# Mask-up products on four quarters of the rows in place of two halves, and the token weights spread by transfers in place of matmuls

## The chip, the cores and the metric

The kernel runs on the 8 cores of one Trainium2 chip. Each core computes 1024 tokens (`TW`): core c takes batch row c // 2 and half c % 2 of its 2048 positions. The cores exchange nothing. The metric is the device time of the slowest core in microseconds, and the median of several executions counts.

## The reference

One layer. First a recurrent block, then a layer norm, a mixture of experts and a second layer norm.

```python
left  = gelu(x @ Wl + bl)
right = rg_lru(conv4(x @ Wr + br))            # a scan over the positions, gates by Wa and Wi
x = layernorm(x + (left * right) @ Wo + bo)

scores = softmax(x @ gate_weight.T)           # 64 scores of a token, the 6 largest are kept
soft   = softmax(flat masked where 0, axis=k) # flat is (T, F=8, K=8): 8 weights for each of 8 experts
def _fused_linear(x, W, qa, qb, scale, w):    # low-rank terms weighted by the 8 token weights w
    return x @ W.T + scale * einsum('tkh,tk->th', einsum('tkr,khr->tkh', einsum('th,krh->tkr', x, qa), qb), w)
def expert(muW, ..., w):
    xe = x + w @ muW.T                        # mask-up: (T, 8) @ (8, 2048)
    return _fused_linear(silu(_fused_linear(xe, gate...)) * _fused_linear(xe, up...), down...)
y = sum over f of expert_f(x, soft[:, f]) * scalar[:, f] + shared(x)
x = layernorm(x + y)
```

The mask-up has an inner dimension of only K = 8: for each expert the 8 weights of a token are multiplied with an 8 x 2048 matrix and added to x.

## The kernel before

Work is laid out by hand as one program per engine, with semaphores between them. Activations lie transposed in SBUF: `X` holds 16 blocks (`KD`) of 128 features x 1024 tokens, `XE` is the same for an expert's input. PSUM has 8 banks of 128 x 512 f32 (`SUB` = 512 tokens, index h = 0 or 1). Weights stream through a ring in SBUF (`RINGT`), loaded by POOL (GpSimd) as DMA issues: `load` waits until the place in the ring was read, then issues (L674).

The order of the expert part: two passes for the shared experts (e_ = 0, 1), then eight routed experts (e_ = 2 to 9, f = e_ - 2). Each pass has gate and up products (`gate_up` L440 for the shared, `gate_up_routed` L452 for the routed, with the low-rank products L461), then `down` in 16 steps (`st`), each with 22 matmuls of 128 rows (L531), and in routed passes two low-rank products L540 on 64 rows each. At step 0 of a routed `down` stands the first half of the low-rank term (`low_rank`, L566, shape 128 rows x 64 columns). The last expert has its own order (`down_tiles`). The adds of the results into `Y` are VectorE's (L1092, L1095).

The next expert (`nxt`) is prepared within `down`:

- gating, in the first shared pass, gives `SOFTC`: 64 rows (8 experts x 8 weights) x 1024 tokens, bf16, written in tiles of 128 tokens (L1200).
- `spread(nxt)` at step 2: two matmuls (L497), 64 rows, with a 0/1 matrix from `CBF`, copy the 8 rows of the expert from `SOFTC` to all 128 partitions, each row 8 times, for both halves of 64 partitions. ScalarE copies the two banks into `W128` (L926), after the AWD semaphore says that the expert before has finished with it.
- `mask_up(nxt, i)` at steps 4 to 11: the matrix lies in `MUT`, with its 8 rows at every eighth partition and zeros between, the first 1024 features in the upper 64 partitions and the others in the lower 64. Four products (L511) of 64 rows and 512 tokens, as two pairs on the two halves of the rows (r = 0, 1), into banks 4, 5, 6 and 7. VectorE adds each to the block of `x` and writes `XE` (L1152).
- `MUT` is loaded by POOL with one transfer (L737, `mu`), at m = 4 of the gate and up products of the expert before.

`W128` has two other readers, both on VectorE: L1107 multiplies the first low-rank product (`qa`, TensorE's L626) with it into `AW`, ahead of which the L461 products can't run, and L1126 does the same for `down` into `AWD`.

SyncE issues four loads at the start (L785), then the loads of `Y` (L792), and at the end the stores of the output. Between them it does nothing. At the start TensorE works on chunks of x and weights as they land (semaphores XS0 to XS4).

Of the kernel before, what the change touches and what calls it, by code (L numbers as in the profile page):

```python
# [18 lines left out]
TW, SUB = 1024, 512  # L19
# [12 lines left out]
def weight_pieces(ins):  # L32
# [42 lines left out]
    for f in range(NF):  # L75
        if ins is None:
            qa = da = qp = qd = mt = None
        else:
            qa = tiles(np.concatenate([gqa[f].reshape(64, D), uqa[f].reshape(64, D)]).T, 0, KD, 0, 128)
            da = tiles(dqa[f].reshape(64, II).T, 0, KI, 0, 64)  # L80
            qp = np.concatenate([q[f].transpose(0, 2, 1).reshape(64, II) for q in (gqb, uqb)])
            qd = dqb[f].transpose(0, 2, 1).reshape(64, D)
            mt = mu[f].T.reshape(8, 2, TW).transpose(1, 0, 2).reshape(16, TW)
        yield ("qa", f), 128, KD * 128, qa
        yield ("dqa", f), 128, KI * 64, da
        yield ("qbp", f), 128, II, qp
        yield ("qbd", f), 64, D, qd
        yield ("mu", f), 16, TW, mt

# [30 lines left out]
def host_cbf():  # L120

    c = np.zeros((128, 1152 + 64), np.float32)
    c[:, 0:128] = np.eye(128)
    for f in range(NF):
        for j in range(128):
            c[f * 8 + ((j % 64) // 8), 128 + f * 128 + j] = 1.0
    c[0, 1152:1216] = 1.0
    return c.astype(bfd)
# [50 lines left out]
class Core:  # L179
# [3 lines left out]
        "BNS MV NMR X1D YN GATE SCT_P SCT_D AWD GUT "  # L183
        "APREP TAP0 AEXP E2X BLN BETA LNV RSTD X1A GEXP W128"
    ).split()
# [36 lines left out]
    def declare(self):  # L222
        nc = self.nc

        def dram(n, s, d=F32, kind="ExternalInput"):
            return nc.dram_tensor(n, s, d, kind=kind).ap()

        self.d_ws = dram("wstream", [self.total])
        self.d_xt = dram("xt", [D, 2 * TW])
        self.d_xn = dram("xn", [TW, D])  # L230
        self.d_vec = dram("vecs", [128, 272])
        self.d_cbf = dram("cbf", [128, 1216], BF16)
        self.d_inv = dram("invm", [1, 64], I32)
        self.d_hmask = dram("hmask", [128, 1])
        self.d_bo = dram("bo", [1, D])
        self.d_gus = dram("gus", [NF, 2, II])
        self.d_dsc = dram("dsc", [NF, D])
        self.d_out = dram("out", [TW, D], F32, "ExternalOutput")

    def alloc(self, cx):  # L240
# [9 lines left out]
        self.SM = sb("SM", [128, 2432], F32)  # L250
        self.CBF = sb("CBF", [128, 1216], BF16)
        self.VEC = sb("VEC", [128, 272], F32)
# [7 lines left out]
        self.AWD = sb("AWDT", [128, SUB], BF16)  # L260
        self.MUT = sb("MUT", [128, TW], BF16)
        self.TT = sb("TT", [128, 3 * SUB], BF16)
# [39 lines left out]
    def prog_tensor(self, e):  # L302
# [79 lines left out]
        for ci in range(KH):  # L382
# [4 lines left out]
            for k in range(KD):  # L387
                for h in range(2):
                    i = wr_mm(ps, base, k, h)
            i.then_inc(rdy[b], 1)  # L390

        e.matmul(group(("inv",), 0)[0:64, 0:64], self.CBF[0:1, 1152:1216], self.INVB[:],
                 start=True, stop=True).then_inc(rdy[0], 1)
# [96 lines left out]

        def spread(f):

            if f == 0:
                evacuated(("gt", 7))
            for h in range(2):
                key = ("w128", f, h)
                e.matmul(group(key, 6 + h), self.CBF[0:64, sl(128 + f * 128, 128)], self.SOFTC[:, sl(h * SUB, SUB)],  # L497
                         start=True, stop=True).then_inc(rdy[6 + h], 1)

        def mask_up(f, i):  # L500

            for j in range(2):
                m, h = divmod(2 * i + j, 2)
                if i == 0 and j == 0:
                    evacuated(("w128", f, 0))
                    evacuated(("w128", f, 1))
                    e.wait_ge(s["MU"], 16 * (f + 1))
                for r in range(2):
                    key = ("mu", f, m + 8 * r, h)
                    b = 4 + 2 * j + r  # L510
                    e.matmul(group(key, b), self.MUT[sl(64 * r, 64), sl(m * 128, 128)],  # L511
                             self.W128[sl(64 * r, 64), sl(h * SUB, SUB)], start=True, stop=True).then_inc(rdy[b], 1)

        def down(e_):
# [28 lines left out]
            for st in range(16):  # L543
# [9 lines left out]
                if nxt < NF and nxt >= 0:  # L553
                    if st == 2:
                        spread(nxt)
                    if 4 <= st < 12:
                        mask_up(nxt, st - 4)
# [90 lines left out]
    def prog_gpsimd(self, g):  # L648
# [83 lines left out]
        def mu(f):  # L732
            if f:
                filled(("mu", f - 1, 15, 1))
            else:
                g.wait_ge(s["PREP"], 4)
            g.dma_start(out=self.MUT[0:128:8, :], in_=source(("mu", f))).then_inc(s["MU"], 16)  # L737

# [42 lines left out]
    def prog_sync(self, q):  # L781
# [7 lines left out]
        for t in range(8):  # L789
            b, n = self.fill["wl", 2 * t]  # L790
            q.wait_ge(self.rdy[b], n)
            q.dma_start(out=self.Y[:, sl(t * D, D)], in_=self.d_xn[sl(t * 128, 128), :]).then_inc(s["XN%d" % t], 16)  # L792
        for t in range(8):
            for h, name in enumerate(("X1A", "X1D")):
# [7 lines left out]
    def prog_scalar(self, a):  # L802
# [10 lines left out]
        a.activation(VEC[:, 216:236], VEC[:, 216:236], AF.Ln, bias=1.0, scale=1.0).then_inc(s["APREP"], 1)  # L813
        a.wait_ge(s["PREP"], 6)

# [96 lines left out]
        for e_ in range(2 + NF):  # L912
            for i in range(2 * KI):
                silu(x, *self.seq[x])
                x += 1
                if e_ == 0:
                    for u in TRANSPOSED.get(8 + i, ()):
                        x1t_low(u)
                    gating(i - 4)
            f = e_ - 1  # L920
            if 0 <= f < NF:
                for h in range(2):
                    ps, fin = full(("w128", f, h))
                    if f and h == 0:
                        a.wait_ge(s["AWD"], 2 * f)
                    a.activation(self.W128[:, sl(h * SUB, SUB)], ps, AF.Identity).then_inc(fin, 1)  # L926
        for t in range(8):
# [4 lines left out]
    def prog_vector(self, v):  # L932
# [14 lines left out]
        v.memset(HST[:, 81:82], LN_EPS).then_inc(s["PREP"], 1)  # L947
        v.memset(self.MUT[:], 0.0).then_inc(s["PREP"], 1)
        v.wait_ge(s["APREP"], 2)
        v.tensor_scalar(VEC[:, 236:256], VEC[:, 216:236], -16.0, None, ALU.mult).then_inc(s["PREP"], 1)  # L950
        v.wait_ge(s["PREP"], 5)
        v.tensor_scalar(VEC[:, 216:236], VEC[:, 216:236], -8.0, None, ALU.mult).then_inc(s["PREP"], 1)
# [146 lines left out]
        for e_ in range(2 + NF):  # L1099
            f, nxt = e_ - 2, e_ - 1  # L1100
            if f >= 0:
                for h in range(2):
                    ps, fin = full(("qa", f, h))
                    if h == 0:
                        read(("w128", f, 0))
                        read(("w128", f, 1))
                    v.tensor_mul(self.AW[:, sl(h * SUB, SUB)], ps, self.W128[:, sl(h * SUB, SUB)]).then_inc(fin, 1)  # L1107
# [33 lines left out]
            for st in range(16):  # L1141
# [3 lines left out]
                if 0 <= nxt < NF and 4 <= st < 12:  # L1145
                    for j in range(2):
                        m, h = divmod(2 * (st - 4) + j, 2)
                        for r in range(2):
                            k = m + 8 * r
                            ps, fin = full(("mu", nxt, k, h))  # L1150
                            c = sl(h * SUB, SUB)
                            v.tensor_add(self.XE[k][:, c], ps, self.x1t(k, h * SUB, SUB)).then_inc(fin, 1)  # L1152
                if 0 <= nxt < NF and st == 14:
# [114 lines left out]
```

## Time and profile before

| what | us |
|---|---|
| median of 3 runs | 3832.3 (3831.7 to 4063.31) |
| the profiled execution, its device time | 3831.88 |
| its span on the slowest core (core 5) | 3830.3 |
| spans of the eight cores | 3817.2 to 3830.3 |
| busy: TensorE, VectorE, ScalarE | 3774.8, 1101.7, 674.9 |

The span runs from the first to the last instruction of the slowest core; the device time has 1.6 us more around it. Busy time of TensorE counts a matmul from its start to its modelled end, so that matmuls which overlap are summed together in a group's busy time; how far apart they start is seen in the timeline. The rows read from the views have a section of their own below.

### The profile page before, as it was taken

The numbers are of one execution on the slowest core, as the hardware profiler recorded it, in microseconds if no ns is written. First come the engines' busy times: TensorE is split into PE (matmuls) and PEld (weight loads), VectorE is DVE, ScalarE is ACT, GpSimd is POOL, SyncE is SP. The second block draws the span as 40 slices with busy tenths as digits, with TensorE's granted clock in tenths as the row PEclk, the third lists the DMA queues.
The fourth block names the chain that finished last, engine by engine and source line by source line (L and its number), as shares of the span: only waits on it lengthen the run. The fifth ranks groups of instructions, "written<-read, shape, count | busy, mean of one in ns | idle before, by whom it ended". The sixth has DMA issues, their size and how long they took to land.

```text
span 3830.3 us, 44907 instructions; the slowest of 8 cores (3817.2 to 3830.3 us)
## 1 busy us (share of the span) xinstructions
PE 3774.8 (99%) x17913; PEld 1655.9 (43%) x17913; DVE 1101.7 (29%) x1528; ACT 674.9 (18%) x761; POOL 296.2 (8%) x557
## 2 busy tenths in 40 slices
PE   7999999999999999999999999999999999999999
PEld 3444444444444444444444444444444444444443
DVE  2633345333322332123141140231411402313115
ACT  1355543555310320000000000000000000000001
POOL 1000000000000000100000001000000000000100
PEclk9999999999999999999999999999999999999999
DMA  9474444444652434534435344444353444444642
GB/s 131 72 117 76 76 84 70 78 78 76 123 132 56 81 62 82 91 62 81 79 71 90 71 80 81 76 77 78 73 91 67 83 80 72 78 80 75 108 85 90
DMA packets 85515, 317.26 MB, mean 83 GB/s; under 512 B 9410, under 2 KB 13122, under 8 KB 84162
## 3 DMA queue, kind: packets, MB, share of 16 engines
q0 software_dynamic: 81424, 297.18, 44.8%
q1 hardware_dynamic: 3890, 17.23, 1.3%
q8 instruction: 148, 2.42, 0.3%
q14 instruction: 53, 0.43, 0.0%
HBM read 602.07 MB, written 8.39 MB: 159 GB/s over the span
## 4 chain that ended last, share of the span: by engine, by line
PE 96%; DMA 3%; DVE 1%; issue 1%; ACT 0%; POOL 0%; DVEq 0%; another core or an unknown queue 0%; ACTq 0%; POOLq 0%
PE PS L452 32%; PE PS L531 18%; PE PS L379 17%; PE PS L339 10%; PE PS L440 7%; PE PS L398 3%; DMA RINGT<-wstream 3%; PE PS L588 2%; PE PS L626 1%; PE PS L461 1%; PE PS L540 1%; PE PS L511 1%; PE PS L566 1%; PE PS L593 0%; DVE Y L1095 0%
## 5 line engine op out<-in xcount | busy, mean ns | idle before, releaser
L452 PE MATMUL PS<-B,RINGT 128*128 128x512 bf16 x5632 | 1230.7, 379 | 0.0
L452 PEld LDWEIGHTS PS<-B,RINGT 128*128 128x128 bf16 x5632 | 544.5, 98 | 679.6 <-issue 33.9
L531 PE MATMUL PS<-RINGT,B 128*128 128x512 bf16 x3168 | 705.0, 379 | 5.5 <-DVE Y L1095 5.5
L379 PE MATMUL PS<-Y,RINGT 128*128 128x512 bf16 x3200 | 692.8, 380 | 2.2 <-DMA RINGT<-wstream 2.2
L1073 DVE TENSOR_TENSOR B<-PS,TT 128x512 bf16<-128x512 f32 x220 | 145.1, 687 | 1381.7 <-ACT TT L894 1166.8
L674 POOL DMA_DIRECT2D RINGT<-wstream x467 | 248.3, 532 | 3391.7 <-PE PS L461 1156.1
L894 ACT ACTIVATE TT<-PS 128x512 bf16<-128x512 f32 x220 | 121.8, 595 | 2058.7 <-PE PS L461 1793.6
L379 PEld LDWEIGHTS PS<-Y,RINGT 128*128 128x128 bf16 x3200 | 313.5, 98 | 381.2 <-issue 4.8
L531 PEld LDWEIGHTS PS<-RINGT,B 128*128 128x128 bf16 x3168 | 300.1, 98 | 396.6 <-issue 51.5
L339 PE MATMUL PS<-X,RINGT 128*128 128x512 bf16 x1920 | 419.0, 381 | 28.2 <-DMA RINGT<-wstream 28.2
L440 PE MATMUL PS<-X,RINGT 128*128 128x512 bf16 x1408 | 307.4, 379 | 1.2 <-DVE X L1051 1.1
L339 PEld LDWEIGHTS PS<-X,RINGT 128*128 128x128 bf16 x1920 | 188.2, 98 | 258.2 <-issue 34.9
L1095 DVE SCALAR_TENSOR_TENSOR Y<-PS,SCAL,Y 128x512 f32<-128x512 f32 x256 | 181.1, 746 | 306.2 <-PE PS L540 281.5
L440 PEld LDWEIGHTS PS<-X,RINGT 128*128 128x128 bf16 x1408 | 136.3, 98 | 163.6 <-issue 1.4
L1152 DVE TENSOR_TENSOR B<-PS,X 128x512 bf16<-128x512 f32 x256 | 158.2, 679 | 0.0
L398 PE MATMUL PS<-RINGT,B 128*128 128x512 bf16 x640 | 142.2, 385 | 4.3 <-DVE PBF L1055 2.7
L398 PEld LDWEIGHTS PS<-RINGT,B 128*128 128x128 bf16 x640 | 63.0, 99 | 81.8 <-issue 9.7
L982 DVE TENSOR_TENSOR Y<-Y 128x1024 f32<-128x1024 f32 x20 | 24.5, 1225 | 163.7 <-ACT Y L837 163.7
L970 DVE SCALAR_TENSOR_TENSOR B<-SM,VEC,B 128x1024 f32<-128x1024 f32 x40 | 51.4, 1284 | 70.2 <-ACT B L826 70.2
L1092 DVE TENSOR_TENSOR Y<-PS,Y 128x512 f32<-128x512 f32 x64 | 44.3, 692 | 94.1 <-PE PS L531 94.1
L982 DVE TENSOR_TENSOR B<-B,Y 128x1024 f32<-128x1024 f32 x20 | 24.5, 1225 | 159.6 <-ACT B L837 159.6
L823 ACT ACTIVATE SM<-PS,VEC 128x1024 f32<-128x1024 f32 x40 | 44.3, 1109 | 140.8 <-PE PS L339 140.8
(128 smaller groups left out, 1503.7 us busy)
## 6 DMA issues: line engine op xcount, KB each, us to landing
RINGT<-wstream POOLq DMA_DIRECT2D x307, 512.0 KB, 6.5
RINGT<-wstream POOLq DMA_DIRECT2D x118, 640.0 KB, 6.0
RINGT<-wstream POOLq DMA_DIRECT2D x38, 768.0 KB, 7.3
Y<-xn SPq DMA_DIRECT2D x8, 1024.0 KB, 6.1
out<-Y SPq DMA_DIRECT2D x16, 512.0 KB, 3.7
X<-xt POOLq DMA_DIRECT2D x6, 1024.0 KB, 25.1
SM<-wstream POOLq DMA_DIRECT2D x16, 256.0 KB, 9.3
SM<-dsc POOLq DMA_DIRECT2D x16, 256.0 KB, 8.7
```

What stands on the lines that cost most here:

```text
L339: return e.matmul(ps[:, sl(h * SUB, SUB)], RT[:, sl(base + k * 128, 128)], self.x1t(k, h * SUB, SUB), start=(k == 0), stop=(k == KD - 1))
L379: i = e.matmul(ps[:, sl(h * SUB, SUB)], RT[:, sl(base + k * 128, 128)], U[k][:, sl(h * SUB, SUB)], start=(k == 0), stop=(k == KH - 1))
L398: return e.matmul(ps, self.RT[k][:, sl(t * 128, 128)], RT[:, sl(base + (k - j) * SUB, SUB)], start=(k == 0), stop=(k == KH - 1))
L440: i = e.matmul(ps, RT[:, sl(base + k * 128, 128)], src[k][:, sl(h * SUB, SUB)], start=(k == 0), stop=(k == KD - 1))
L452: e.matmul(ps, RT[:, sl(base + k * 128, 128)], self.XE[k][:, sl(h * SUB, SUB)], start=(k == 0), stop=False)
L531: i = e.matmul(ps, self.GU[k][:, sl(t * 128, 128)], RT[:, sl(base + (k - j) * SUB, SUB)], start=(k == 0), stop=(k == KI - 1 and not routed))
L588: e.matmul(ps, self.GU[k][:, sl(t * 128, 128)], w, start=(k == 0), stop=False)
L674: g.dma_start(out=self.RINGT[:, sl(ring.base[k], ring.size[k])], in_=source(src)).then_inc(self.rg[r], 16)
L894: a.activation(self.TT[:, sl((x % 3) * SUB, SUB)], ps, AF.Silu).then_inc(fin, 1)
L1073: v.tensor_mul(self.GU[m][:, sl(h * SUB, SUB)], ps, self.TT[:, sl((x % 3) * SUB, SUB)]).then_inc(fin, 1)
L1095: v.scalar_tensor_tensor(self.y(t, n), ps, self.SCAL[:, c:c + 1], self.y(t, n), ALU.mult, ALU.add).then_inc(fin, 1)
L1152: v.tensor_add(self.XE[k][:, c], ps, self.x1t(k, h * SUB, SUB)).then_inc(fin, 1)
```

## The change

- `MUT` is laid out for quarters: four strips of 512 features, strip r at partitions 32r to 32r + 7, with zeros in 32r + 8 to 32r + 31. POOL fills it with four transfers of 8 rows in place of one of 16.
- A new tile `W8` holds the expert's 8 rows of `SOFTC` at partitions 32r to 32r + 7 of each quarter, zeros between. SyncE fills it with four transfers from SBUF to SBUF.
- `mask_up` issues four products of 32 rows, one on each quarter, into banks 4 to 7. There are as many products as before (4 per step, 8 steps). The order of the blocks changes: k = 4r + c.
- `spread` is gone, with ScalarE's copies. `W128` is filled by SyncE with 16 transfers from SBUF to SBUF for an expert, each of 8 rows of `SOFTC` to every eighth partition of a half. VectorE waits for them ahead of L1107 (semaphore W128D).
- `CBF` loses the 0/1 matrices: 192 columns in place of 1216.
- VectorE's prologue has one memset more (`W8`) and a smaller one (`MUT`), and the counts on PREP move by one.

```diff
-            mt = mu[f].T.reshape(8, 2, TW).transpose(1, 0, 2).reshape(16, TW)
+            mt = mu[f].T.reshape(8, 4, SUB).transpose(1, 0, 2).reshape(32, SUB)
...
-        self.CBF = sb("CBF", [128, 1216], BF16)
+        self.CBF = sb("CBF", [128, 192], BF16)
-        self.MUT = sb("MUT", [128, TW], BF16)
+        self.MUT = sb("MUT", [128, SUB], BF16)
+        self.W8 = sb("W8", [128, TW], BF16)
...
-        def spread(f):
-
-            if f == 0:
-                evacuated(("gt", 7))
-            for h in range(2):
-                key = ("w128", f, h)
-                e.matmul(group(key, 6 + h), self.CBF[0:64, sl(128 + f * 128, 128)], self.SOFTC[:, sl(h * SUB, SUB)],
-                         start=True, stop=True).then_inc(rdy[6 + h], 1)
-
         def mask_up(f, i):
 
-            for j in range(2):
-                m, h = divmod(2 * i + j, 2)
-                if i == 0 and j == 0:
-                    evacuated(("w128", f, 0))
-                    evacuated(("w128", f, 1))
-                    e.wait_ge(s["MU"], 16 * (f + 1))
-                for r in range(2):
-                    key = ("mu", f, m + 8 * r, h)
-                    b = 4 + 2 * j + r
-                    e.matmul(group(key, b), self.MUT[sl(64 * r, 64), sl(m * 128, 128)],
-                             self.W128[sl(64 * r, 64), sl(h * SUB, SUB)], start=True, stop=True).then_inc(rdy[b], 1)
+            c, h = divmod(i, 2)
+            if i == 0:
+                e.wait_ge(s["W8"], 64 * (f + 1))
+                e.wait_ge(s["MU"], 64 * (f + 1))
+            for r in range(4):
+                b = 4 + r
+                e.matmul(group(("mu", f, 4 * r + c, h), b), self.MUT[sl(32 * r, 32), sl(c * 128, 128)],
+                         self.W8[sl(32 * r, 32), sl(h * SUB, SUB)], start=True, stop=True).then_inc(rdy[b], 1)
...
-                    if st == 2:
-                        spread(nxt)
...
-                g.wait_ge(s["PREP"], 4)
-            g.dma_start(out=self.MUT[0:128:8, :], in_=source(("mu", f))).then_inc(s["MU"], 16)
+                g.wait_ge(s["PREP"], 5)
+            for r in range(4):
+                g.dma_start(out=self.MUT[sl(32 * r, 8), :], in_=source(("mu", f))[sl(8 * r, 8), :]).then_inc(s["MU"], 16)
...
+        b, n = self.fill["gt", 7]
+        q.wait_ge(self.done[b], n)
+        for f in range(NF):
+            if f:
+                b, n = self.fill["mu", f - 1, 15, 1]
+                q.wait_ge(self.rdy[b], n)
+            else:
+                q.wait_ge(s["PREP"], 5)
+            for r in range(4):
+                q.dma_start(out=self.W8[sl(32 * r, 8), :], in_=self.SOFTC[sl(f * 8, 8), :]).then_inc(s["W8"], 16)
+            if f:
+                q.wait_ge(s["AWD"], 2 * f)
+            for j in range(2):
+                for r in range(8):
+                    q.dma_start(out=self.W128[64 * j + r:64 * j + 64:8, :], in_=self.SOFTC[sl(f * 8, 8), :]).then_inc(
+                        s["W128D"], 16)
...
-            f = e_ - 1
-            if 0 <= f < NF:
-                for h in range(2):
-                    ps, fin = full(("w128", f, h))
-                    if f and h == 0:
-                        a.wait_ge(s["AWD"], 2 * f)
-                    a.activation(self.W128[:, sl(h * SUB, SUB)], ps, AF.Identity).then_inc(fin, 1)
...
         v.memset(self.MUT[:], 0.0).then_inc(s["PREP"], 1)
+        v.memset(self.W8[:], 0.0).then_inc(s["PREP"], 1)
...
                     if h == 0:
-                        read(("w128", f, 0))
-                        read(("w128", f, 1))
+                        v.wait_ge(s["W128D"], 256 * (f + 1))
...
-                    for j in range(2):
-                        m, h = divmod(2 * (st - 4) + j, 2)
-                        for r in range(2):
-                            k = m + 8 * r
-                            ps, fin = full(("mu", nxt, k, h))
-                            c = sl(h * SUB, SUB)
-                            v.tensor_add(self.XE[k][:, c], ps, self.x1t(k, h * SUB, SUB)).then_inc(fin, 1)
+                    m, h = divmod(st - 4, 2)
+                    for r in range(4):
+                        k = m + 4 * r
+                        ps, fin = full(("mu", nxt, k, h))
+                        c = sl(h * SUB, SUB)
+                        v.tensor_add(self.XE[k][:, c], ps, self.x1t(k, h * SUB, SUB)).then_inc(fin, 1)
```

## Rows read from the trace of the kernel before

**Rows 1.** The page: span, and busy us (share) xinstructions of each engine

```profile
span 3830.3 us, 44907 instructions; the slowest of 8 cores (3817.2 to 3830.3 us)
...
PE 3774.8 (99%) x17913; PEld 1655.9 (43%) x17913; DVE 1101.7 (29%) x1528; ACT 674.9 (18%) x761; POOL 296.2 (8%) x557
```

**Rows 2.** TensorE's waits: line <- releaser: us, times, longest (first two of nine rows)

```profile
PE PS L339 <- DMA RINGT<-wstream: 28.2, 6, 13.6
PE PS L531 <- DVE Y L1095: 5.5, 7, 0.8
```

**Rows 3.** Lines by form, TensorE: xcount | busy us, mean ns

```profile
L511 PE MATMUL PS<-W128T,MUT 64*128 64x512 bf16 x256 | 38.2, 377 | 0.0
```

**Rows 4.** TensorE's timeline, first routed `down`: start us, us, engine line, xcount

```profile
1957.12 0.39 PE L540 MATMUL PS<-SM,AWDT 64*128 64x512 bf16 x2
...
1957.87 4.92 PE L531 MATMUL PS<-RINGT,B 128*128 128x512 bf16 x22
1962.72 0.39 PE L540 MATMUL PS<-SM,AWDT 64*128 64x512 bf16 x2
1963.04 4.92 PE L531 MATMUL PS<-RINGT,B 128*128 128x512 bf16 x22
1967.90 0.39 PE L540 MATMUL PS<-SM,AWDT 64*128 64x512 bf16 x2
1968.12 0.60 PE L511 MATMUL PS<-W128T,MUT 64*128 64x512 bf16 x4
1968.65 4.92 PE L531 MATMUL PS<-RINGT,B 128*128 128x512 bf16 x22
```

**Rows 5.** The same view, the low-rank product in between

```profile
1938.68 4.92 PE L531 MATMUL PS<-RINGT,B 128*128 128x512 bf16 x22
1943.53 2.56 PE L566 MATMUL PS<-B,RINGT 128*64 128x512 bf16 x22
```

**Rows 6.** The same view, `down` of the second shared pass

```profile
1705.33 0.60 PE L497 MATMUL PS<-SOFTC,CBF 64*128 64x512 bf16 x2
1705.86 9.67 PE L531 MATMUL PS<-RINGT,B 128*128 128x512 bf16 x44
1715.46 0.61 PE L511 MATMUL PS<-W128T,MUT 64*128 64x512 bf16 x4
1716.00 4.92 PE L531 MATMUL PS<-RINGT,B 128*128 128x512 bf16 x22
```

**Rows 7.** VectorE's timeline in a mask-up step: the adds into XE

```profile
1969.72 2.47 DVE L1152 TENSOR_TENSOR B<-PS,X 128x512 bf16<-128x512 f32 x4
```

**Rows 8.** VectorE's timeline where the last tile of SOFTC is copied

```profile
1463.74 0.21 DVE L1200 COPY SOFTC<-PS 64x128 bf16<-64x128 bf16 x1
```

**Rows 9.** VectorE's timeline: last readers and next reader of W128

```profile
1946.21 1.41 DVE L1126 TENSOR_TENSOR AWDT<-PS,W128T 64x512 bf16<-64x512 f32 x2 [4.99 <-PE PS L566]
...
2032.49 0.69 DVE L1107 TENSOR_TENSOR AW<-PS,W128T 128x512 bf16<-128x512 f32 x1 [2.29 <-PE PS L626]
```

**Rows 10.** DMA issues: xcount, KB each, median us from issue to landing

```profile
out<-Y SPq DMA_DIRECT2D x16, 512.0 KB, 3.7
...
MUT<-wstream POOLq DMA_DIRECT2D x8, 32.0 KB, 11.5
```

**Rows 11.** The timeline of all engines at the start

```profile
1.49 0.42 SPq L785 DMA_DIRECT2D CBF<-cbf  x1
...
1.96 0.42 SPq L785 DMA_DIRECT2D INV<-invm  x1
...
59.94 2.32 PE L339 MATMUL PS<-X,RINGT 128*128 128x512 bf16 x10 [1.03 <-DMA RINGT<-wstream]
```

**Rows 12.** POOL's timeline, its first ring loads after the load of MUT

```profile
1823.70 1.08 POOL L674 DMA_DIRECT2D RINGT<-wstream  x2 [10.44 <-PE PS L461]
```

**Rows 13.** DMA of the first 55 us by queue: packets, MB, share of 16 engines

```profile
q0 software_dynamic: 4881, 6.73, 99.0%
q1 hardware_dynamic: 434, 0.45, 3.0%
```

More of the change, by code:

```diff
@@ L87, in weight_pieces @@
         yield ("qbd", f), 64, D, qd
-        yield ("mu", f), 16, TW, mt
+        yield ("mu", f), 32, SUB, mt
 def weight_table():
@@ L120, in host_cbf @@
 def host_cbf():
-    c = np.zeros((128, 1152 + 64), np.float32)
+    c = np.zeros((128, 192), np.float32)
     c[:, 0:128] = np.eye(128)
[L124 to L127, printed above, removed]
+    c[0, 128:192] = 1.0
     return c.astype(bfd)
@@ L183 @@
         "BNS MV NMR X1D YN GATE SCT_P SCT_D AWD GUT "
-        "APREP TAP0 AEXP E2X BLN BETA LNV RSTD X1A GEXP W128"
+        "APREP TAP0 AEXP E2X BLN BETA LNV RSTD X1A GEXP W8 W128D"
     ).split()
@@ L231, in declare @@
         self.d_vec = dram("vecs", [128, 272])
-        self.d_cbf = dram("cbf", [128, 1216], BF16)
+        self.d_cbf = dram("cbf", [128, 192], BF16)
         self.d_inv = dram("invm", [1, 64], I32)
@@ L390, in prog_tensor @@
             i.then_inc(rdy[b], 1)
-        e.matmul(group(("inv",), 0)[0:64, 0:64], self.CBF[0:1, 1152:1216], self.INVB[:],
+        e.matmul(group(("inv",), 0)[0:64, 0:64], self.CBF[0:1, 128:192], self.INVB[:],
                  start=True, stop=True).then_inc(rdy[0], 1)
@@ L813, in prog_scalar @@
         a.activation(VEC[:, 216:236], VEC[:, 216:236], AF.Ln, bias=1.0, scale=1.0).then_inc(s["APREP"], 1)
-        a.wait_ge(s["PREP"], 6)
+        a.wait_ge(s["PREP"], 7)
         for p in range(2):
@@ L948, in prog_vector @@
         v.memset(self.MUT[:], 0.0).then_inc(s["PREP"], 1)
+        v.memset(self.W8[:], 0.0).then_inc(s["PREP"], 1)
         v.wait_ge(s["APREP"], 2)
         v.tensor_scalar(VEC[:, 236:256], VEC[:, 216:236], -16.0, None, ALU.mult).then_inc(s["PREP"], 1)
-        v.wait_ge(s["PREP"], 5)
+        v.wait_ge(s["PREP"], 6)
         v.tensor_scalar(VEC[:, 216:236], VEC[:, 216:236], -8.0, None, ALU.mult).then_inc(s["PREP"], 1)
```

## The prediction

> **What bounds the kernel now.** First the page's header and busy table: TensorE is busy 99% of the span on the slowest core, and the eight cores differ by 13 us [rows 1]. Then TensorE's waits: 28.2 us for the weight stream at the start, then no row above 5.5 us, and none for the mask-up work [rows 2]. So a change counts only by what it does to TensorE's own stream of slots, to the start, or by a new wait. Third, the lines by form: the 256 mask-up products (L511) have 38.2 us of busy time, 377 ns each, but that says little, since busy times of pipelined matmuls overlap [rows 3]. I therefore read slots from start to start in the timeline.
>
> There 22 plain matmuls of `down` take 4.86 us until the next kind starts, 0.22 us apart [rows 4]. In a step of a routed expert without mask-up (1962.72), the two L540 products start together and the next plain matmul starts 0.32 us later. In a step with mask-up (1967.90), 0.22 us pass to the first L511 and 0.53 us more to the next plain matmul, 0.75 in all. Four L511 products thus cost 0.43 us: two pairs, each pair in one 0.22 slot, though each product shows 0.38 us of its own. Two products on different halves of the rows share a slot.
>
> The same rows show a price beside the slots. The last of the 22 matmuls at 1963.04 starts 0.38 us before that group ends, at 1967.58; the next L540 starts at 1967.90: 0.32 instead of 0.22. The way back (L540 alone, then plain) is 0.32 again. Each change of the array's shape, from 128*128 to 64*128 or back, costs about 0.10 us. Where the shape stays (L540 to L511, both 64*128) the step is 0.22. A third shape pays too: from 128*128 to 128*64 (L566) it is 1943.53 - (1938.68 + 4.92 - 0.38) = 0.31 [rows 5].
>
> **Part 1, the spread products go.** In the routed steps with a spread, 1957.12 to 1957.87 is 0.75 us; without it 0.32: 0.43 us each, for the seven experts after the first [rows 4], 7 x 0.43 = 3.0 us. For the first, in the second shared pass, there is no L540 beside it: 1705.33 to 1705.86 is 0.53, and the entry from the last plain matmul is 0.31; without the spread that is one plain step of 0.22, so 0.53 + 0.31 - 0.22 = 0.62 us [rows 6]. Sum 3.6 us. The two ScalarE copies behind them (L926) go as well, from an engine that is 18% busy [rows 1]: nothing.
>
> **Part 2, four products in one slot.** Each of the 8 steps of 8 experts has one group of four on quarters of the rows in place of two pairs. The trace has no 32-row product. Lower bound of its price: one slot, 0.22 us, as the two halves do; upper: one slot for each product, 0.86. I take one slot, since the nearest rows are those of the halves, which overlap fully. Eight steps in the second shared pass then go from 0.54 (1715.46 to 1716.00) to 0.32: 8 x 0.22 = 1.8 us [rows 6].
>
> In the 56 routed steps the group stands behind the two L540 products, of 64 rows. Before, both had one shape; now the shape changes between them. That price isn't shown either: below it is nothing, above it is what every change seen costs, 0.10. I take 0.10, because all three kinds that rows show (to half rows, to half columns, and back) cost it [rows 4, 5]. The step goes from 0.75 to 0.32 + 0.32 = 0.64, so 0.11 x 56 = 6.2 us. Without the new change it would be 0.21 x 56 = 11.8.
>
> The Trainium skill (TensorEngine Tiling (Array Packing), Key Properties) says that switching the tiling mode, not merely the tile, drains TensorE. The trace agrees for the modes that it has, with 0.10 us a change. By the rule the step from halves to quarters pays and the gain is the smaller one; with no drain it would be 5.6 us more.
>
> Does VectorE keep up? It waits for the products and adds them to XE. In the mask-up step at 1968.12 its four adds (L1152) run from 1969.72 to 1972.19 [rows 7]; the next mask-up products come a step of 5.61 us later, at 1973.73 (1968.12 + 5.61, by the starts of the plain groups, 1963.04 and 1968.65 [rows 4]). The step becomes 0.11 us shorter and the four banks are wanted together: 1.4 us of slack stay. Its work is the same in number and size.
>
> **Part 3, the transfers.** SyncE now issues 4 small transfers into W8 and 16 into W128 per expert. Its queue does nothing between the loads of Y and the stores at the end, so its waits hold up nobody but the stores; they come after the last expert's `down`, a whole pass behind its last wait. SOFTC is complete at 1463.95 [rows 8] and the first quarters are wanted at 1715, 250 us later. For later experts W8 can be filled once the previous mask-up is over, a whole pass of gate and up ahead, which is over the 85 us below. The tight one is W128: it may be overwritten after AWD of the expert before (1946.21 + 1.41 = 1947.6) and is wanted by L1107 at 2032.5: 84.9 us [rows 9]. SBUF-to-SBUF transfers aren't in the trace. SyncE needs 0.42 us to issue one, and its 512 KB stores land in 3.7 us; the 32 KB one into MUT, on the other queue, takes 11.5 [rows 10]. From below 16 x 0.42 + 3.7 = 10 us; from above all in series, 16 x 11.5 = 184 us, a stall of 99 us for each of seven experts. I take 16 x 0.42 + 11.5 = 18 us, since SyncE issues its transfers 0.45 us apart without waiting for them [rows 11]: hidden with 66 us to spare. Without this cover each expert would pay the excess at L1107, where TensorE's first L461 stands behind it.
>
> MUT is filled by four transfers in place of one. POOL issues one in 0.54 us (1.08 for two), so it is 1.6 us later with the ring load behind them; after that it idles 10.4 us for a ring slot, which absorbs the delay at once [rows 12]. Nothing. W8's memset and the smaller one of MUT add about half a us to VectorE at the start, where it only waits for the first products.
>
> **Part 4, CBF.** It shrinks from 304 to 48 KB. The software queue alone keeps all 16 DMA engines 99.0% busy over the first 55 us [rows 13], and TensorE's last wait on them there ends at 59.9 [rows 11]. The hardware queue took 3.0% of the 55 us for 0.45 MB; CBF's 256 KB less are 256/440 of it, 0.9 us [rows 13]. Below: nothing, if the last chunk is late for another reason; above: 256 KB at the pace of the whole, (6.73 + 0.45) MB in 55 us, 2.0 us. I take 0.9, since the packets' own time is shown.
>
> **Sum.** 3.6 + 1.8 + 6.2 + 0.9 = 12.5 us. The profiled execution took 3831.9 us (3830.3 of span and 1.6 around it); less 12.5 it is 3819.4. The median shown is 0.4 higher, 3832.3, so I predict 3819.8.
>
> **Rivals.** *A, no price from halves to quarters.* If loading weights of 32 rows isn't held up by running 64-row products, the 56 steps keep 0.10 us more each: 3819.8 - 5.6 = 3814.2. For it: the two L540 weight loads and those of L511 run together today. Against: every change of shape in the rows costs. Chance 0.13.
>
> *B, four quarters need more than a slot.* If they go as two pairs, 0.22 us more in 64 steps is 14.1 us: 3833.9, no gain at all. A partial overlap lies between; halfway, 0.11 us a group, is 7.0 us more, 3826.8. For it: four banks are written at once, which no row shows. Against: two are, at no cost. Chance 0.09 (0.06 partial, 0.03 pairs). The Trainium skill (TensorE: Matmul & The Clock Gate, Measured speedup vs the span model) gives four row tiles a speedup of 3.07, not 4: as an estimate from that page a group takes 4 x 0.22 / 3.07 = 0.29 us, and the sum loses 0.07 x 64 = 4.5 us. No row here shows it.
>
> *C, slower than before.* The quarters don't overlap: four slots in place of the one assumed, at each of the 64 groups. That is 3 x 0.22 x 64 = 42.2 us more, 3862, 30 us slower than before. It turns to a loss from 12.5/64 = 0.20 us above one slot, a group of 0.42 us. Chance 0.02.
>
> *D, the change misses its aim: the matmuls gone from TensorE return as a wait for the small transfers.* It begins where the 16 take over 84.9 us, 5.3 us each in series. At 6 us each it is 11.1 x 7 = 78 us, 3898, over 2% slower from (77 + 12.5)/7 = 12.8 us of excess per expert on. For it: 11.5 us for one small transfer. Against: they are issued without waiting for each other. Chance 0.02.
>
> *Forecast:* 3819.8, with 3816 to 3824 as its own range for the start, where the cores already differ by 13 us [rows 1]. Chance 0.74.
>
> **How the numbers follow.** The range 3812 to 3828 holds the forecast and A (0.87) and the partial part of B (0.06): it reaches below to A with the upper bound for CBF, above to partial overlap. About 2% (77 us) is what a measurement can tell from no change: forecast, A, B and C lie within it (0.98), D partly beyond (0.01), and no case reaches 3756; I leave 0.01 for faster, none of it worked out.
>
> **What the profile after will show.** In a routed step of `down`: L540 to L511 0.32 us and L511 to L531 0.32, four L511 in one group; 0.22 for the first would be A, over 0.42 for the second C. At the eight steps of the shared pass 0.32 instead of 0.54. No L497, no L926. No wait of L1107 on W128, else D. The first full stretch of TensorE should begin about 0.9 us earlier than 59.9, though the start differs between cores more than that. The prediction is wrong if these hold and the span doesn't fall by 10 to 16 us: then something late, such as a ring load held up at POOL, took it back.

## The result, and the profile after

| | before | after |
|---|---|---|
| median, us | 3832.1 | 3820.4 |
| profiled execution, us | 3831.9 | 3818.8 |
| its span on the slowest core | 3830.3 | 3817.1 |

The ratio is 0.9969, with a 95% interval of 0.9959 to 0.9979: faster by 0.3%, 11.7 us. The forecast was 3819.8. Both kernels have executions in which one die or both ran at a lower clock; the ratio and all times below leave these out, while the two medians of the table take in all nine executions of each kernel and would move by 0.2 us or less without them.

TensorE's timeline in the first routed `down`, slowest core (start us, us, engine line, xcount; L526 was L540, L497 are now the mask-up products, L517 was L531):

```profile
1952.80 0.39 PE L526 MATMUL PS<-SM,AWDT 64*128 64x512 bf16 x2
1953.12 4.92 PE L517 MATMUL PS<-RINGT,B 128*128 128x512 bf16 x21
...
1963.16 0.39 PE L526 MATMUL PS<-SM,AWDT 64*128 64x512 bf16 x2
1963.48 0.39 PE L497 MATMUL PS<-W,MUT 32*128 32x512 bf16 x4
1963.81 4.92 PE L517 MATMUL PS<-RINGT,B 128*128 128x512 bf16 x21
```

The two steps answer to 1957.12 and 1967.90 in [rows 4]. Where the spread stood, 0.75 us became 0.32. In a mask-up step the group of four products is shown with 0.39 us, the time of one of them; from L526 to L497 it is now 0.32 where two kinds of one shape had 0.22, and 0.33 back to the plain products: 0.65 in place of 0.75. (Where x21 stands instead of x22, the record of one matmul is missing from the trace; the starts don't depend on it.)

The same view in the second shared pass, against [rows 6]: 1718.03 to 1718.35 is 0.32 in place of 0.54.

```profile
1718.03 0.40 PE L497 MATMUL PS<-W,MUT 32*128 32x512 bf16 x4
1718.35 4.92 PE L517 MATMUL PS<-RINGT,B 128*128 128x512 bf16 x22
```

Three starts cut TensorE's stream into parts: first gate product, first routed product, last matmul. Before, in the timeline of core 5:

```profile
1296.11 2.10 PE L440 MATMUL PS<-X,RINGT 128*128 128x512 bf16 x9
...
1772.76 2.54 PE L626 MATMUL PS<-B,RINGT 128*128 128x512 bf16 x11
...
3821.20 0.39 PE L593 MATMUL PS<-SM,AWDT 64*128 64x512 bf16 x1
```

and after, core 2:

```profile
1293.88 2.32 PE L438 MATMUL PS<-X,RINGT 128*128 128x512 bf16 x10
...
1768.45 2.75 PE L610 MATMUL PS<-B,RINGT 128*128 128x512 bf16 x12
...
3808.02 0.39 PE L577 MATMUL PS<-SM,AWDT 64*128 64x512 bf16 x1
```

| part, us | before | after | less |
|---|---|---|---|
| the eight routed experts | 2048.44 | 2039.57 | 8.87 |
| the two shared passes | 476.65 | 474.57 | 2.1 |
| up to the first gate product | 1296.1 | 1293.9 | 2.2 |

The first line is the same on all eight cores to 0.01 us, the second to 0.2. The third, which starts with the first instruction of the span, is not: it spreads over more than 10 us between the cores of one execution. So 10.9 us of the gain (8.87 + 2.1) are fixed, and only the rest of the medians' 11.7, 0.8 us, can come from the part ahead of the first gate product, the start included.

The waits of TensorE (us, times, longest) are those of [rows 2] in kind and size; nothing waits for W8, MUT or W128 (the first and third of 14 rows):

```profile
PE PS L337 <- DMA RINGT<-wstream: 27.0, 5, 13.4
...
PE PS L517 <- DVE Y L1090: 5.5, 7, 0.8
```

The row between them, 36 idle stretches of 0.16 us ahead of L517 with no releaser, is one of records that are missing: the profile of again_quarters, the same kernel, has the same routed part without this row.

SyncE's timeline behind the first AWD, and VectorE's where it first wants W128 again, against [rows 9]:

```profile
1943.38 9.71 SPq L792 DMA_DIRECT2D W128T<-SOFTC  x16
```

```profile
2026.84 0.69 DVE L1101 TENSOR_TENSOR AW<-PS,W128T 128x512 bf16<-128x512 f32 x1 [2.22 <-PE PS L610]
```

The 16 issues take 9.7 us, and L1101 still waits only for the products, 83 us after the first issue. POOL's four loads of MUT take 2.0 us, and it idles 9.3 us at the next ring slot, against 10.4 in [rows 12]:

```profile
1807.58 2.01 POOL L722 DMA_DIRECT2D MUT<-wstream  x4
1809.56 0.57 POOL L658 DMA_DIRECT2D RINGT<-wstream  x1
1819.40 1.08 POOL L658 DMA_DIRECT2D RINGT<-wstream  x2 [9.27 <-PE PS L459]
```

### The profile page after: what moved, and what is told of

Same layout as the page of the kernel before. It is cut to its first block, busy times and chain, and to the rows that moved or that the text cites. A ratio compares the mean times of both kernels' runs of the same rounds, so it can differ in the third digit from the quotient of the medians.

```text
span 3817.1 us, 44650 instructions; the slowest of 8 cores (3806.4 to 3817.1 us)
## 1 busy us (share of the span) xinstructions
PE 3740.2 (98%) x17543; PEld 1654.0 (43%) x17897; DVE 1101.9 (29%) x1529; ACT 666.0 (17%) x745; POOL 309.8 (8%) x581
## 4 chain that ended last, share of the span: by engine, by line
PE 95%; DMA 2%; issue 1%; DVE 1%; ACT 0%; POOL 0%; DVEq 0%; another core or an unknown queue 0%; ACTq 0%; POOLq 0%
PE PS L450 32%; PE PS L517 18%; PE PS L377 17%; PE PS L337 10%; PE PS L438 7%; PE PS L396 3%; DMA RINGT<-wstream 2%; PE PS L572 2%; PE PS L610 1%; PE PS L459 1%; PE PS L526 1%; PE PS L497 1%; PE PS L550 1%; PE PS L577 0%; DVE Y L1090 0%
## 5 line engine op out<-in xcount | busy, mean ns | idle before, releaser
L517 PE MATMUL PS<-RINGT,B 128*128 128x512 bf16 x3090 | 694.5, 379 | 13.4 <-issue 5.7
L517 PEld LDWEIGHTS PS<-RINGT,B 128*128 128x128 bf16 x3168 | 300.1, 98 | 382.5 <-issue 37.0
L337 PE MATMUL PS<-X,RINGT 128*128 128x512 bf16 x1882 | 420.0, 383 | 29.2 <-DMA RINGT<-wstream 27.0
L337 PEld LDWEIGHTS PS<-X,RINGT 128*128 128x128 bf16 x1920 | 189.1, 99 | 259.2 <-issue 37.7
L1090 DVE SCALAR_TENSOR_TENSOR Y<-PS,SCAL,Y 128x512 f32<-128x512 f32 x256 | 181.1, 746 | 297.6 <-PE PS L526 272.6
L396 PE MATMUL PS<-RINGT,B 128*128 128x512 bf16 x626 | 140.0, 382 | 4.6 <-DVE PBF L1050 2.8
```

The source lines that it names most:

```text
L337: return e.matmul(ps[:, sl(h * SUB, SUB)], RT[:, sl(base + k * 128, 128)], self.x1t(k, h * SUB, SUB), start=(k == 0), stop=(k == KD - 1))
L396: return e.matmul(ps, self.RT[k][:, sl(t * 128, 128)], RT[:, sl(base + (k - j) * SUB, SUB)], start=(k == 0), stop=(k == KH - 1))
L517: i = e.matmul(ps, self.GU[k][:, sl(t * 128, 128)], RT[:, sl(base + (k - j) * SUB, SUB)], start=(k == 0), stop=(k == KI - 1 and not routed))
L1090: v.scalar_tensor_tensor(self.y(t, n), ps, self.SCAL[:, c:c + 1], self.y(t, n), ALU.mult, ALU.add).then_inc(fin, 1)
```

## The experiments

All edits are against the changed kernel. The ratios are to the kernel before, which ran beside them on other chips than the first: 3829.9 us beside again_quarters, e1_halves, e3_wide_start and e7_banks_6_7, 3830.7 beside e4_apart, e5_one_strip and e6_late_w128, 3830.1 beside e8_apart_adds_first and e9_mask_first. "Above the changed kernel" is against the 3818.6 us of again_quarters; the routed part, from the first routed product to the last matmul, tells more, as it hardly differs between cores.

**The changed kernel again (again_quarters).**

> The changed kernel once more, as the yardstick on this chip. Every theory: about 11.7 us below the kernel before, 3820.4; from the first routed product to the end 2039.6 us, from the first gate product to the first routed one 474.5 to 474.6 us, on every core, as in its first profile.

Measured: 3818.6 us, ratio 0.9972 (0.9960 to 0.9984). Routed part 2039.58 us, shared part 474.5 to 474.6, on every core. The start differs again: the first gate product stands between 1282.1 and 1296.2 us.

**Products on halves, everything else changed (e1_halves).**

```diff
-            for r in range(4):
-                b = 4 + r
-                e.matmul(group(("mu", f, 4 * r + c, h), b), self.MUT[sl(32 * r, 32), sl(c * 128, 128)],
-                         self.W8[sl(32 * r, 32), sl(h * SUB, SUB)], start=True, stop=True).then_inc(rdy[b], 1)
+            for h in range(2):
+                for r in range(2):
+                    b = 4 + 2 * h + r
+                    e.matmul(group(("mu", f, 8 * r + i, h), b), self.MUT[sl(64 * r, 64), sl(i * 128, 128)],
+                             self.W8[sl(64 * r, 64), sl(h * SUB, SUB)], start=True, stop=True).then_inc(rdy[b], 1)
```

(With it, MUT and W8 are laid out for halves, two transfers fill each in place of four, and VectorE's adds take the blocks in the matching order; these lines are left out here.)

> Mask-up products back on two halves of the rows (two pairs a step, 64 rows each); the weights still come by transfers and CBF stays small. My theory: a pair costs a slot, and the two pairs need no change of shape behind the two low-rank products, so a routed step goes from 0.65 back to 0.75 us (56 x 0.10 = 5.8 us) and a step of the shared pass from 0.33 to 0.54 (8 x 0.21 = 1.7 us): 7.5 us above the changed kernel, 3828, which is 4.3 us below the kernel before. Rival, the gain comes from the spread products and the transfers alone: same time as the changed kernel. Rival, quarters bring a full slot in each of 64 steps: 14 us above the changed kernel, 3834.

Measured: 3826.7 us, ratio 0.9991 (0.9979 to 1.0003), 8.1 above the changed kernel. The timeline:

```profile
1966.37 0.39 PE L526 MATMUL PS<-SM,AWDT 64*128 64x512 bf16 x2
1966.59 0.59 PE L497 MATMUL PS<-W,MUT 64*128 64x512 bf16 x4
1967.12 4.92 PE L517 MATMUL PS<-RINGT,B 128*128 128x512 bf16 x22
```

From L526 to L497 and on to the plain products it is 0.22 and 0.53 again, 0.75 together. The routed part is 2045.45 us, 5.87 above the changed kernel: 0.105 for each of 56 steps. The shared part is 1.7 above it. Against the kernel before, the routed part is 2.99 us shorter: in this part only the seven spreads are gone from TensorE's stream, 0.43 each. The two halves of the change add up: 5.87 + 2.99 = 8.86 of the 8.87 us. The rival of a full slot per group, 14 us, falls.

**One strip of rows for all four (e5_one_strip).**

```diff
-                e.matmul(group(("mu", f, 4 * r + c, h), b), self.MUT[sl(32 * r, 32), sl(c * 128, 128)],
-                         self.W8[sl(32 * r, 32), sl(h * SUB, SUB)], start=True, stop=True).then_inc(rdy[b], 1)
+                e.matmul(group(("mu", f, 4 * r + c, h), b), self.MUT[0:32, sl(c * 128, 128)],
+                         self.W8[0:32, sl(h * SUB, SUB)], start=True, stop=True).then_inc(rdy[b], 1)
```

> All four products of a group read the first strip of 32 rows, weights and token weights (so the other three strips of the mask-up matrix are left out of the computation). Instructions, banks and shapes are the same as in the changed kernel. My theory: they share a slot only because they stand on different rows, so a group takes four slots: 3 x 0.216 x 64 = 41.5 us more, 3862, the price of rival C. Rival, what lets them overlap is their shape or the four banks: no change, 3820.

Measured: 3859.7 us, from a single execution. The timeline:

```profile
1968.33 0.39 PE L526 MATMUL PS<-SM,AWDT 64*128 64x512 bf16 x2
1968.65 1.03 PE L497 MATMUL PS<-W,MUT 32*128 32x512 bf16 x4
1969.61 4.92 PE L517 MATMUL PS<-RINGT,B 128*128 128x512 bf16 x22
```

The group takes 0.96 us until the plain products instead of 0.33: three slots of 0.21 more. The routed part is 2075.31, 35.7 us above the changed kernel; 56 x 0.64 is 35.8. Shape, banks and counts are the same, so it is the distinct rows that let the four share a slot.

**The group apart from the low-rank products (e4_apart).**

```diff
+                    if routed and r == 1 and nxt < NF and 4 <= st < 12:
+                        mask_up(nxt, st - 4)
                     for k in range(KI):
...
-                    if 4 <= st < 12:
+                    if 4 <= st < 12 and not routed:
                         mask_up(nxt, st - 4)
```

> The changed kernel, but in routed passes the group of four mask-up products stands in the middle of the step's plain products, away from the two low-rank products. Same products, one change of shape more per step (four in place of three). My theory: each change costs 0.10 us wherever it stands, so 56 x 0.10 = 5.6 us more, 3826. Rival, it is the step from half rows to quarter rows that is dear, or any position costs the same: 3820. Rival, each stop in the middle costs VectorE's order as well and TensorE waits for banks 4 to 7: over 10 us more.

Measured: 3903.4 us, ratio 1.0189 (1.0166 to 1.0212), 85 above the changed kernel. My expectation missed by 77 us; the third rival holds. TensorE's timeline:

```profile
1994.78 0.81 PE L497 MATMUL PS<-W,MUT 32*128 32x512 bf16 x2
1995.82 0.37 PE L497 MATMUL PS<-W,MUT 32*128 32x512 bf16 x1 [0.23 <-DVE B L1147]
1996.41 0.37 PE L497 MATMUL PS<-W,MUT 32*128 32x512 bf16 x1 [0.23 <-DVE B L1147]
1996.72 2.55 PE L519 MATMUL PS<-RINGT,B 128*128 128x512 bf16 x11
```

and VectorE's of the same step:

```profile
1992.47 1.41 DVE L1092 SCALAR_TENSOR_TENSOR Y<-PS,SCAL,Y 128x512 f32<-128x512 f32 x2 [3.42 <-PE PS L528]
1993.80 2.47 DVE L1147 TENSOR_TENSOR B<-PS,X 128x512 bf16<-128x512 f32 x4
```

VectorE idles 3.42 us for the low-rank products, though banks 4 to 7 have been full since the middle of the step: its order puts the adds into Y first. It empties the four banks only from 1993.80 on, and the next group, wanted at 1994.78, comes one product at a time behind it.

**The same, with VectorE's order mended (e8_apart_adds_first).**

```diff
-                for t in (tp, tp + 4):
-                    y_add(e_, n, t)
-                if 0 <= nxt < NF and 4 <= st < 12:
+                masks = 0 <= nxt < NF and 4 <= st < 12
+                if not (f >= 0 and masks):
+                    for t in (tp, tp + 4):
+                        y_add(e_, n, t)
+                if masks:
...
                         v.tensor_add(self.XE[k][:, c], ps, self.x1t(k, h * SUB, SUB)).then_inc(fin, 1)
+                if f >= 0 and masks:
+                    for t in (tp, tp + 4):
+                        y_add(e_, n, t)
```

> As e4_apart (the group of four in the middle of the plain products, one change of shape more per routed step), but VectorE does the step's four adds into XE ahead of the two adds into Y, in the order in which TensorE now makes them. My theory: the 84 us of e4_apart were a wait for banks 4 to 7, emptied only after the adds into Y; with the order mended only the change of shape stays, 56 x 0.10 = 5.6 us above the changed kernel, 3824 on this chip. Rival, the wait stays in part or passes to the banks of the down products: 3840 or more. Rival, the change of shape costs only next to other small products: 3819.

Measured: 3824.8 us, ratio 0.9987 (0.9975 to 0.9999), about 6 above the changed kernel. Timeline:

```profile
1986.02 0.39 PE L528 MATMUL PS<-SM,AWDT 64*128 64x512 bf16 x2
1986.35 2.55 PE L519 MATMUL PS<-RINGT,B 128*128 128x512 bf16 x11
1988.83 0.39 PE L497 MATMUL PS<-W,MUT 32*128 32x512 bf16 x4
1989.15 2.55 PE L519 MATMUL PS<-RINGT,B 128*128 128x512 bf16 x11
```

The waits are gone. The routed part is 2045.53, 5.95 us above the changed kernel: 0.106 for each of the 56 changes of shape more. So 79 of the 85 us were the order of VectorE's adds, and 6 the change of shape.

**Quarters ahead of halves (e9_mask_first).** The edit moves `mask_up(nxt, st - 4)` ahead of `lora(st)` in routed steps.

> The changed kernel, but in routed steps the four products on quarters stand ahead of the two low-rank products on halves: from the full array to quarters, to halves, back. As many changes of shape. My theory: each costs 0.10 us in either direction: same time as the changed kernel, 3819 on this chip. Rival, only the change to smaller strips costs (or only that to larger): 5 us less or more.

Measured: 3818.8 us, ratio 0.9971 (0.9958 to 0.9983). The timeline:

```profile
1962.45 0.40 PE L497 MATMUL PS<-W,MUT 32*128 32x512 bf16 x4
1962.78 0.39 PE L526 MATMUL PS<-SM,AWDT 64*128 64x512 bf16 x2
1963.10 4.92 PE L517 MATMUL PS<-RINGT,B 128*128 128x512 bf16 x22
```

From quarters to halves it is 0.33 us, from halves to the full array 0.32. The routed part is 2039.62, 0.05 above the changed kernel. Now one change of a step is to smaller strips and two are to larger ones, the other way round than before, so the price is the same in either direction.

**Late transfers into W128 (e6_late_w128).**

```diff
                 q.wait_ge(s["AWD"], 2 * f)
+                b, n = self.fill["dn", f + 1, 3, 7]
+                q.wait_ge(self.rdy[b], n)
```

> The changed kernel, but for seven experts the 16 transfers into W128 begin only once the last down product of the pass before is done, so the 85 us that hid them are gone: they begin 3.6 us ahead of the wish for W128. By my prediction: what they take beyond that stands in front of the first low-rank products of each expert; by the 18 us that I took, 14 us of excess, 7 x 14 = 98 us more, 3918. By the trace of the changed kernel they take 10.7 us, so 7 us of excess; if TensorE is stopped by all of it, 50 us more, 3870. Rival: VectorE waits, but TensorE has the gate and up products of the first block (13.9 us) between its qa products and the first that needs AW, so it is not stopped at all: 3820, with VectorE's wait shown ahead of AW.

Measured: 3836.9 and 3842.1 us, some 18 to 24 above the changed kernel; no theory had that size. SyncE, then VectorE, then TensorE, on the slowest core:

```profile
2023.16 10.62 SPq L794 DMA_DIRECT2D W128T<-SOFTC  x16
```

```profile
2037.88 1.29 DVE L1103 TENSOR_TENSOR AW<-PS,W128T 128x512 bf16<-128x512 f32 x2 [13.31 <-DMA W128T<-SOFTC]
```

```profile
2029.90 7.07 PE L450 MATMUL PS<-B,RINGT 128*128 128x512 bf16 x32
2038.71 2.53 PE L450 MATMUL PS<-B,RINGT 128*128 128x512 bf16 x11 [1.74 <-DVE AW L1103]
```

From the first issue to VectorE's start it is 14.7 us, so the transfers need that long here, beside ring loads. VectorE waits 13.3 us for them, but TensorE stops for only 1.7 (1.9 by the starts, 2036.81 to 2038.71). The stop isn't at the first L459, where the prediction put it: TensorE does 32 products of the first block in banks 4 and 5, and then needs bank 6, which holds the first of the two qa products until VectorE has multiplied it with W128.

Seven such waits of VectorE sum to 93.1 us on this core, and the seven stops of TensorE to 12.1 us as the waits show them, 13.2 by the starts. Yet the routed part is 18.2 us longer (6 to 18, by core). The other 5.0 us come behind the three longest stops: there the granted clock of TensorE fell from 1.00 to 0.50, its lower level of 1.2 GHz, and its matmuls start 0.43 us apart in place of 0.22 until it is back. The timeline, and the view by windows (us, PE busy, granted clock, DMA share, GB/s), behind the stop of the fourth expert that waits:

```profile
2806.70 3.49 PE L450 MATMUL PS<-B,RINGT 128*128 128x512 bf16 x8 [2.23 <-DVE AW L1103]
```

```profile
2806.70:2809.70 3.00, 3.00 (x8) 0.50 0.02 5
2809.70:2812.70 3.00, 3.00 (x15) 0.96 0.00 0
```

Each of these three falls costs 1.6 to 1.7 us beside the stop. Behind the four shorter stops of this core the clock stayed at 1.00.

**CBF wide at the start (e3_wide_start).** CBF's first 192 columns and, in a transfer of its own, the other 1024 into AW, unused then.

```diff
-        for dst, src in ((self.VEC[:], self.d_vec), (self.CBF[:], self.d_cbf),
+        for dst, src in ((self.VEC[:], self.d_vec), (self.CBF[:], self.d_cbf[:, 0:192]),
+                         (self.AW[:], self.d_cbf[:, 192:1216]),
```

> The changed kernel, but the start loads the 256 KB more of CBF as before (into a tile that is not used yet), in one transfer more. My theory: the DMA engines bound the start, so TensorE gets its last chunk of x and weights about 0.9 us later and the whole is 0.9 us longer, 3821.3. Rival, those packets fit between others and nothing moves: same time as the changed kernel. Rival, they cost at the mean pace of the start: 2.0 us, 3822.4. The differences between cores at the start (13 us) may hide all of it; then the packets' time in the trace decides.

Measured: 3819.6 us, ratio 0.9984 (0.9957 to 1.0011), against 3818.6 for the changed kernel beside it, whose own runs lie between 3817.8 and 3821.2. That is the sign and size expected, but inside the scatter. The mean span of all eight cores is steadier than the slowest one: it is 3812.3 us here (eight executions) against 3811.4 in again_quarters (five), 0.9 more with a standard error of 0.3. In the changed kernel's trace the hardware queue takes 1.5% of the first 55 us in place of 3.0% in [rows 13]:

```profile
q1 hardware_dynamic: 434, 0.19, 1.5%
```

That is 0.8 us of all 16 DMA engines. By the mean over the cores something of it reaches the end, but how much isn't settled.

**Step 2 in banks 6 and 7 (e7_banks_6_7).**

```diff
-                    b = 2 * (st % 2) + r
+                    b = 6 + r if routed and st == 2 else 2 * (st % 2) + r
```

(in `main` and in `lora`)

> The changed kernel with one edit: in routed passes the two results of step 2 of the down products go into banks 6 and 7, which the spread products no longer hold, in place of banks 0 and 1. My theory: TensorE's wait of 0.78 us at step 2 for VectorE to empty banks 0 and 1 goes in all seven passes, 5.5 us: 3815. Rival, the wait comes back at step 3 or 4, since VectorE is one result behind: same time as the changed kernel.

Measured: 3813.2 us, ratio 0.9955 (0.9939 to 0.9972), 5.4 below the changed kernel. Steps 1 and 2 in the changed kernel's timeline, then in this one's:

```profile
1946.57 0.60 PE L526 MATMUL PS<-SM,AWDT 64*128 64x512 bf16 x4
1947.96 1.24 PE L517 MATMUL PS<-RINGT,B 128*128 128x512 bf16 x5 [0.78 <-DVE Y L1090]
```

```profile
1947.48 0.60 PE L526 MATMUL PS<-SM,AWDT 64*128 64x512 bf16 x4
1948.02 4.92 PE L517 MATMUL PS<-RINGT,B 128*128 128x512 bf16 x22
```

The plain products follow the four L526 after 0.54 us in place of 1.39, 0.78 of it idle. The routed part is 2033.70, 5.88 below the changed kernel, 0.84 in each of seven passes, and TensorE's wait for L1090 is gone from the list. This version beats both kernels. Whether the kernel before could have used other banks in the same way was not tried.

## Why the forecast held, and which of its steps missed

- **The spread products** (3.0 us and 0.62): in the routed passes 0.43 us each was right; e1_halves shows the seven alone, 2.99 us. In the second shared pass `down` lost about what was forecast (2.4), 2.33 us (from its first L531 or L517 to the first routed product, 81.77 us before and 79.44 after), but the two shared passes together lost 2.1 us and not 2.4. TensorE's waits at the small gating transposes (L479) are 0.3 us longer, 2.1 in place of 1.8. That was in no step of the prediction, and its cause wasn't tried; e1_halves has the 2.1 too, so it isn't the quarters.
- **Four in one slot**: right, 0.33 to the plain products instead of 0.54. Less the 0.10 of the change that is 0.23 us a group, so the estimate of 0.29 in rival B isn't seen either. Rival B's and C's prices are excluded by the timeline, and e5_one_strip shows C's at work: 0.64 us a group.
- **The change from halves to quarters**: taken as 0.10, measured 0.10 (0.32 in place of 0.22). The gain of a routed step was put at 0.11 and is 0.105; over 56 steps 5.9 us and not 6.2. e8_apart_adds_first and e9_mask_first show the price twice more. The rule of the Trainium skill (TensorEngine Tiling (Array Packing), Key Properties), that a new tiling mode drains TensorE while another tile of the same mode doesn't, agrees with all of them; rival A falls.
- **The transfers into W128**: hidden, as forecast. Their size was put too high, 18 us; they take 10.7 nearly alone (first issue at 1943.38, end of the last packet in the trace at 1954.08) and 14.7 beside ring loads. But the sentence on what the stall would cost missed: it set the place of the stop at the first L461. e6_late_w128 shows that the stop comes sooner, at bank 6, yet behind 32 products, so 13.3 us of VectorE's wait cost a stop of 1.9. VectorE started at 2037.88 and TensorE 0.83 us later; for no stop at all it may start as late as 2029.90 + 32 x 0.216 - 0.83 = 2036.0. Its products were there at 2026.8 in the changed kernel, so rival D's threshold lies some 9 us higher than I put it, and its 78 us were too many. What that rival lacked is the fall of the clock behind a long stop, 5.0 of the 18.2 us on the slowest core.
- **CBF** (0.9 us): open in size. The prediction's own working, 3.0% of 55 us times 256/440, gives 0.96. 11.7 - 10.9 = 0.8 us is left for it, and e3_wide_start gives 1.0, both within the scatter of the start; only the mean over the cores, 0.9 with a standard error of 0.3, speaks against nothing. The sign that the prediction named, a first full stretch 0.9 us ahead of 59.9, can't be read: the last pause of over 0.9 us between two starts of the first products (L339 before, L337 after) ends between 26 and 60 us on the eight cores before, and between 44 and 58 after.
- The two misses of size, 0.3 us each, and the sum of 12.5 against 11.7 lie well inside the range. The misses lie on one side, so the sum doesn't owe its place to errors that cancel.

## What to carry to other kernels

Small products with few rows are cheap only when they stand on distinct strips of the array's rows, and then the whole group costs one slot; count slots from start to start, since busy times overlap. Each change between the full array, halves and quarters costs 0.10 us here, so a finer split beside products of a coarser one gains only half of its slot: 0.105 us instead of 0.21. Before moving products within a step, look at the order in which the other engine empties their banks: here that cost 13 times the change of shape.

## What the runs showed that I had not expected

- The start differs between neighbouring cores in every execution. In each pair (0 and 1, 2 and 3, 4 and 5, 6 and 7) one core is 3 to 13 us later (e6_late_w128, which differs by core in the routed part too, is left out), and which of the two it is varies: 3808.1 and 3816.2 us in the first pair of the profile after, 3816.3 and 3808.4 in the next execution. In the profiles before and after they differ by under 1 us from the first gate product on. So the slowest core's time always holds the later start, and a fraction of a us saved there doesn't stand out in it.
- A group of four quarter products is recorded as 0.39 us, where one of its products has 384 ns; the busy time of all 256 mask-up products fell from 38.2 to 25.2 us, a difference of 13.0, while TensorE's stream lost 5.9 + 1.7 = 7.6 us to them.
- A late transfer costs more than its stop when the stop is long: in e6_late_w128 TensorE's clock fell to 0.50 behind three of seven stops.
- Moving the four products by half a step, with no product added and one change of shape more, made the kernel 85 us slower, the largest effect of all the runs.
